# Four modulation rows of an adaptive-layernorm block: one full-precision product each, or products of upper and lower parts

### What is the reference?

```python
mod = (silu(c) @ wmod).reshape(4, 6, 1, -1)      # c: (4, 512), wmod: (512, 3072)
sa, ca, ga, sb, cb, gb = (mod[:, i] for i in range(6))
ga = (2 * (ga >= 0) - 1) * maximum(abs(ga), 0.25)
gb = (2 * (gb >= 0) - 1) * maximum(abs(gb), 0.25)
h = layernorm(x) * (1 + ca) + sa                 # x: (4, 2048, 512)
x = x + ga * attn(h)      # linear attention with elu + 1 features, output product, gelu
h = layernorm(x) * (1 + cb) + sb
return x + gb * ffn(h)    # rows and weights rounded to a 6-bit grid in blocks of 32, one product
```

### Which lines change?

Each of the four late `wmod` groups is split into an fp32r upper part (ScalarE) and a lower part (the first by VectorE, the other three by GpSimd, four subtractions each). The buffers of the output and feed-forward weights hold these parts for a while. silu(c) is split as well: its parts lie in columns 0 to 3 and 32 to 35 of a 36-column operand. A late row is now eight fp32r matmuls, and `row_in` adds the two row groups of the result in two steps. The order of work in the front is rearranged on TensorE, ScalarE, GpSimd and VectorE; at the end of chunk 4 `vv(4, 3)` moves ahead of the transposes of chunk 5.

```diff
...
+        STC = 36
+        st_hl = crow[:, 0:KB * STC].rearrange("p (k c) -> p k c", c=STC)
+        ROW_HL = ((wp_hi, wp_lo), (wd_hi, wd_lo), (wp_hi, wp_lo), (wd_hi, wd_lo))
         MOD_ROOM = ((2, wof), (5, misc), (3, wof), (4, xr))
...
             sem, ("casa_ok", "casa_cp", "col_ok", "ca1_ok", "sa_ok", "saw_ok", "saw_cp", "bias_ok", "bias_cp"))
...
             spill(0)
-            sp.wait_ge(row_ok, 1)
+            sp.wait_ge(rlo_ok, 1)
             load_wmod(2)
...
             sp.dma_start(rows_dram[:, GB, :], rows[0:NB, GB, :]).then_inc(gb_st, 16)
-            sp.wait_ge(row_ok, 3)
+            sp.wait_ge(rlo_ok, 3)
             sp.dma_start(wof[:, :, :], wo_v).then_inc(wo_ld, 16)
...
             def late_row(m):
-                grp, room = MOD_ROOM[m]
-                pe.wait_ge(wmod_ld[grp], 16)
...
+                hi, lo = ROW_HL[m]
+                pe.wait_ge(st_ok, 3)
+                pe.wait_ge(rlo_ok, m + 1)
                 pe.wait_ge(*((hlo_ok, 3), (saw_cp, 2), (saw_cp, 3), (row_cp, 2))[m])
-                mod_row(ROW_BANKS[m], room).then_inc(row_ok, 1)
+                for kb in range(KB):
+                    pe.matmul(ROW_BANKS[m][0:STC, :], st_hl[:, kb, :], hi[:, kb, :], start=kb == 0, stop=False)
+                    last = pe.matmul(ROW_BANKS[m][0:STC, :], st_hl[:, kb, :], lo[:, kb, :], start=False, stop=kb == KB - 1)
+                last.then_inc(row_ok, 1)
...
             vv(0, 1)
+            kk(0, 2)
+            vv(0, 2)
             ta(1, 0)
             ta(1, 1)
-            kk(0, 2)
-            vv(0, 2)
-            late_row(1)
+            kk(0, 3)
             ta(1, 2)
             ta(1, 3)
-            kk(0, 3)
             vv(0, 3)
             kk(1, 0)
+            late_row(1)
             vv(1, 0)
...
             kk(1, 1)
+            vv(1, 1)
             shift_columns(Q_)
-            vv(1, 1)
             late_row(2)
...
             vv(2, 0)
+            kk(2, 1)
             for kb in range(KB):
                 ffn_weight_columns(kb)
-            kk(2, 1)
             vv(2, 1)
+            kk(2, 2)
             ta(3, 0)
             ta(3, 1)
-            kk(2, 2)
             vv(2, 2)
...
             const_row(0)
+            vv(4, 3)
             ta(5, 0)
             ta(5, 1)
-            vv(4, 3)
             for j in range(BLAG, NCH):
...
                     act.wait_ge(wo_ld, 16)
+                    act.wait_ge(row_ok, 4)
                     when(act, o_done, TT * CB * m)
...
                 act.wait_ge(c_ok, NB)
+                act.wait_ge(row_ok, 4)
                 nc.scalar.activation(crow[:, :], ek[:, :], ACT.Identity).then_inc(chi_ok, 1)
...
+            def row_high(m):
+                grp, room = MOD_ROOM[m]
+                act.wait_ge(wmod_ld[grp], 16)
+                if m >= 2:
+                    act.wait_ge(row_ok, m - 1)
+                nc.scalar.activation(ROW_HL[m][0][:, :, :], room[:, :, :], ACT.Identity).then_inc(rhi_ok, 1)
...
                     when(act, wd_st, 32 * (NB - 1 - m))
+                    act.wait_ge(row_ok, 4)
                 act.wait_ge(wds_ok, i + 1)
...
             h_high(0, 3)
+            row_high(0)
             act.wait_ge(bias_cp, 3)
...
             exp_k(0, 1)
+            exp_k(0, 2)
             h_high(1, 0)
             h_high(1, 1)
-            exp_k(0, 2)
+            row_high(1)
             h_high(1, 2)
             h_high(1, 3)
+            row_high(2)
             exp_k(0, 3)
+            row_high(3)
             exp_k(1, 0)
...
             exp_k(2, 0)
+            exp_k(2, 1)
             wd_copy(0)
...
             wd_copy(3)
-            exp_k(2, 1)
             wd_high(3, 0)
...
         def _(pool):
+            def row_low(m):
+                hi, lo = ROW_HL[m]
+                pool.wait_ge(rhi_ok, m + 1)
+                for kb in range(KB):
+                    last = nc.gpsimd.tensor_tensor(lo[:, kb, :], MOD_ROOM[m][1][:, kb, :], hi[:, kb, :].bitcast(f32), ALU.subtract)
+                last.then_inc(rlo_ok, 1)
...
             rstd_a(1)
+            row_low(1)
+            row_low(2)
             rstd_a(2)
+            row_low(3)
             rstd_a(3)
...
+            def row_low():
+                dve.wait_ge(rhi_ok, 1)
+                nc.vector.tensor_tensor(wp_lo[:, :, :], MOD_ROOM[0][1][:, :, :], wp_hi[:, :, :].bitcast(f32),
+                                        ALU.subtract).then_inc(rlo_ok, 1)
...
                 r = MOD_ROWS[m]
+                by = -1.0 / D if r == CB1 else 1.0
                 dve.wait_ge(row_ok, m + 1)
-                nc.vector.tensor_scalar(rows[0:NB, r, :], ROW_BANKS[m][0:NB, :], 1.0 if r == CB1 else 0.0,
-                                        -1.0 / D if r == CB1 else 1.0, ALU.add, ALU.mult).then_inc(row_cp, 1)
+                nc.vector.tensor_scalar(rows[0:NB, r, :], ROW_BANKS[m][32:32 + NB, :], by, by if r == CB1 else 0.0,
+                                        ALU.mult, ALU.add).then_inc(row_lo, 1)
+                dve.wait_ge(row_lo, m + 1)
+                nc.vector.scalar_tensor_tensor(out=rows[0:NB, r, :], in0=ROW_BANKS[m][0:NB, :], scalar=by,
+                                               in1=rows[0:NB, r, :], op0=ALU.mult, op1=ALU.add).then_inc(row_cp, 1)
...
             nc.vector.tensor_tensor(st[:, :, :], ct[:, :, :], sg[:, 0, :, :], ALU.mult).then_inc(silu_v, 1)
+            nc.vector.memset(crow[:, :].bitcast(f32), 0.0).then_inc(st_ok, 1)
+            dve.wait_ge(silu_v, 3)
+            dve.wait_ge(st_ok, 1)
+            nc.vector.tensor_copy(st_hl[:, :, 0:NB], st[:, :, :]).then_inc(st_ok, 1)
+            dve.wait_ge(st_ok, 2)
+            nc.vector.tensor_tensor(st_hl[:, :, 32:32 + NB], st[:, :, :], st_hl[:, :, 0:NB].bitcast(f32),
+                                    ALU.subtract).then_inc(st_ok, 1)
             stats_a(0)
...
             shift_copy(K_)
+            row_low()
             shift_bias(K_, BK, BK1, 0)
+            shift_copy(V_)
+            k_of(0, 0)
+            shift_bias(V_, BV, None, 3)
+            v_of(0, 0)
+            row_in(0)
             stats_a(1)
-            shift_copy(V_)
-            shift_bias(V_, BV, None, 3)
-            k_of(0, 0)
-            row_in(0)
-            v_of(0, 0)
-            norm_a(1)
             k_of(0, 1)
             v_of(0, 1)
-            h_low(1, 0)
-            w_low(Q_)
-            h_low(1, 1)
+            norm_a(1)
             k_of(0, 2)
             v_of(0, 2)
-            row_in(1)
+            h_low(1, 0)
+            h_low(1, 1)
+            w_low(Q_)
             h_low(1, 2)
...
             k_of(1, 0)
+            row_in(1)
+            v_of(1, 0)
             norm_a(2)
             shift_copy(Q_)
-            v_of(1, 0)
-            ffn_weight(0)
+            away_from_zero(GA, 0)
             k_of(1, 1)
             v_of(1, 1)
-            away_from_zero(GA, 0)
+            away_from_zero(GB, 1)
             shift_bias(Q_, BQ, BQ1, 5)
+            ffn_weight(0)
+            h_low(2, 0)
+            h_low(2, 1)
             ffn_weight(1)
-            away_from_zero(GB, 1)
-            h_low(2, 0)
+            k_of(1, 2)
+            v_of(1, 2)
             row_in(2)
             ffn_weight(2)
-            h_low(2, 1)
-            k_of(1, 2)
-            v_of(1, 2)
-            ffn_weight(3)
             h_low(2, 2)
...
             row_in(3)
+            ffn_weight(3)
             bias_row()
+            k_of(2, 0)
+            v_of(2, 0)
             stats_a(3)
-            k_of(2, 0)
+            k_of(2, 1)
+            v_of(2, 1)
             norm_a(3)
-            v_of(2, 0)
-            k_of(2, 1)
             wd_low(3, 0)
-            v_of(2, 1)
             wd_low(3, 1)
...
```

More of the change, by code:

```diff
@@ L152, in adaln_block @@
             sem, ("casa_ok", "casa_cp", "col_ok", "ca1_ok", "sa_ok", "saw_ok", "saw_cp", "bias_ok", "bias_cp"))
-        row_ok, row_cp, row_up, rows_fin, wd_q, wd_t, wd_cp, wds_ok, wd_hi_ok, wd_lo_ok = map(
-            sem, ("row_ok", "row_cp", "row_up", "rows_fin", "wd_q", "wd_t", "wd_cp", "wds_ok", "wd_hi_ok", "wd_lo_ok"))
+        rhi_ok, rlo_ok, st_ok, row_lo, row_ok, row_cp, row_up, rows_fin, wd_q, wd_t, wd_cp, wds_ok, wd_hi_ok, wd_lo_ok = map(
+            sem, ("rhi_ok", "rlo_ok", "st_ok", "row_lo", "row_ok", "row_cp", "row_up", "rows_fin", "wd_q", "wd_t", "wd_cp", "wds_ok", "wd_hi_ok", "wd_lo_ok"))
         sta_ok, rsa_ok, xn_ok, t_done, hhi_ok, hlo_ok, k_mm, v_mm, ke_ok, k_ok, v_ok, kvs = map(
```

### Where does the old version spend its time?

How to read it: one execution, slowest core, us unless ns; L and a number is a source line. 1 busy time by engine, 2 the same in 40 slices (tenths; PEclk the granted TensorE clock), 3 DMA queues, 4 the chain that set the end, 5 groups by cost and what they waited for, 6 DMA issues and landing times.

```text
span 1016.2 us, 13517 instructions
## 1 busy us (share of the span) xinstructions
PE 986.3 (97%) x4508; PEld 791.3 (78%) x4508; DVE 816.3 (80%) x1576; ACT 587.6 (58%) x969; POOL 462.2 (45%) x439
## 2 busy tenths in 40 slices
PE   6999999999999999999999999999999999999996
PEld 2567887888888888888888888888888787787775
DVE  5677759787969879796978888797887778879895
ACT  3334567656557466555746557574656765755831
POOL 0001322644617173461717355180725446577695
PEclk9999999999999999999999999999999999999998
DMA  9738555614234352443435242363523224443111
GB/s 320 270 124 291 208 207 180 215 36 152 114 121 159 124 187 101 135 179 124 156 124 166 96 151 104 127 239 124 166 111 127 94 63 135 166 145 129 58 63 63
DMA packets 47781, 148.79 MB, mean 146 GB/s; under 512 B 4680, under 2 KB 4680, under 8 KB 37984
## 3 DMA queue, kind: packets, MB, share of 16 engines
q1 hardware_dynamic: 47712, 147.93, 40.5%
HBM read 91.25 MB, written 56.66 MB: 146 GB/s over the span
## 4 chain that ended last, share of the span: by engine, by line
PE 82%; DVE 7%; POOL 4%; issue 3%; ACT 2%; DMA 1%; SPq 0%; ACTq 0%; DVEq 0%; POOLq 0%
PE kvq_ps L384 46%; PE o_ps L384 24%; PE ta_ps L384 3%; PE ta_ps L402 3%; PE tx_ps L484 2%; PE o_ps L505 2%; POOL h L1159 1%; DVE xr L1435 1%; POOL h L1155 1%; DMA wof<-wmod 1%; DVE h L1489 1%; DMA xa<-x 1%; POOL g L1168 1%; POOL xa L1141 1%; DVE hu_lo L1443 1%
## 5 line engine op out<-in xcount | busy, mean ns | idle before, releaser
L384 PE MATMUL kvq_ps<-hu_hi,w_hi 128*128 128x512 f32 x512 | 203.2, 397 | 0.4 <-DVE ek L1395 0.4
L384 PE MATMUL kvq_ps<-hu_lo,w_hi 128*128 128x512 f32 x512 | 199.7, 390 | 0.0
L384 PE MATMUL kvq_ps<-hu_hi,w_lo 128*128 128x512 f32 x512 | 199.5, 390 | 0.0
L1141 POOL TENSOR_TENSOR g<-g,rows 128x512 f32<-128x512 f32 x52 | 73.5, 1422 | 241.1 <-ACT g L804 241.1
L1155 POOL TENSOR_TENSOR h<-h,rows 128x512 f32<-128x512 f32 x64 | 98.0, 1535 | 68.2 <-ACT h L813 68.2
L384 PEld LDWEIGHTS kvq_ps<-hu_hi,w_hi 128*128 128x128 f32 x512 | 96.1, 188 | 22.6 <-DVE ek L1385 2.1
L384 PEld LDWEIGHTS kvq_ps<-hu_lo,w_hi 128*128 128x128 f32 x512 | 96.1, 188 | 20.6
L384 PEld LDWEIGHTS kvq_ps<-hu_hi,w_lo 128*128 128x128 f32 x512 | 96.2, 188 | 19.0
L761 ACT ACTIVATE xr<-kvq_ps,b_all 128x512 f32<-128x512 f32 x64 | 43.9, 686 | 110.0 <-PE kvq_ps L384 109.7
L384 PE MATMUL o_ps<-wd_hi,xd_hi 128*128 128x512 f32 x256 | 103.5, 404 | 0.1
L384 PE MATMUL kvq_ps<-hq_hi,w_hi 128*128 128x512 f32 x256 | 101.5, 396 | 1.2 <-DVE xr L1418 1.0
(11 more groups left out here) (175 smaller groups left out, 2243.3 us busy)
## 6 DMA issues: line engine op xcount, KB each, us to landing
xa<-x SPq DMA_DIRECT2D x16, 1024.0 KB, 7.0
h_spill<-hu_hi SPq DMA_DIRECT2D x16, 1024.0 KB, 9.2
h_spill<-hu_lo SPq DMA_DIRECT2D x16, 1024.0 KB, 11.1
hq_hi<-h_spill SPq DMA_DIRECT2D x16, 1024.0 KB, 4.8
hq_lo<-h_spill SPq DMA_DIRECT2D x16, 1024.0 KB, 6.9
misc<-x SPq DMA_DIRECT2D x64, 256.0 KB, 2.7
out<-g SPq DMA_DIRECT2D x52, 256.0 KB, 2.0
rows<-mod_rows SPq DMA_DIRECT2D x16, 256.0 KB, 3.9
```

The costliest lines, as they stand in the source:

```text
L384: last = pe.matmul(psum, a, b, start=start and m == 0, stop=stop and m == len(parts) - 1)
L1141: nc.gpsimd.tensor_tensor(gt(b)[:, t, :], gt(b)[:, t, :], rows[:, GA, :], ALU.mult).then_inc(gg_ok, 1)
```

### What were the times without the change?

| | before |
|---|---|
| median of 3 runs (lowest to highest), us | 1020.46 (1019.73 to 1020.47) |
| profiled execution: own time / span, us | 1018.04 / 1016.2 |
| busy share of the span: PE, DVE, ACT, POOL | 97%, 80%, 58%, 45% |
| chain that ended last: PE, DVE, POOL | 82%, 7%, 4% |
| waits of PE in 0 to 160 us | 9.6 us for the first `wmod` group, then 0.4 and 0.3 us |
| one `row_in` on DVE (4x512), us | 0.68 |
| one upper part of a 128x2048 weight on ACT (L834), us | 1.89 to 1.91 |

### Faster or slower?

The edit hardly moved the run time (-0.4%).

| | before | after |
|---|---|---|
| median of 6 runs (lowest to highest), us | 1020.47 (1019.73 to 1020.71) | 1016.38 (1015.96 to 1016.72) |
| ratio, 95% interval | | 0.996 (0.9948 to 0.9973) |
| profiled execution: own time / span, us | 1018.04 / 1016.2 | 1015.96 / 1014.2 |
| first K product `kk(0, 0)` starts, us | 20.80 | 21.55 |
| first attention product `attn(0, 0)` starts, us | 177.35 | 175.31 |

The kernel is faster by 4.1 us, 0.4%. They are compared between two instructions that both have. From the first K product to the first attention product the kernel after needs 2.79 us less. From there to one late attention product at 886 to 889 us both need the same, 711.2 us: what the front saves is kept.

The account below looks back on a forecast made before the run. The prediction took TensorE to bound the kernel where the change acts. Rows 6.7 us plus about 1 us of idle time, 7.7, less 1.2 for waits, gave 6.5: 1020.5 - 6.5 = 1014.0 us, 8 times in 10 between 1011.8 and 1017.5.

Parts of the forecast that it names:

- 5.5 us from the rows: Four late rows on TensorE in the front: 4 x 1.68 = 6.7 us saved, before 1.2 us taken off for waits.
- 1 us from the move: TensorE at 160 to 200 us: of 1.5 us idle, about 1 back, as chunk 5's transposes wait behind a ready product.
- the gross saving: TensorE in the front: 6.7 us from four late rows and about 1 us of idle time, together 7.7 us.
- The price of a row: Eight fp32r matmuls of a late row on TensorE: 1.85 us, in place of about 3.5 us.
- 1.2 us for short waits: VectorE between some 60 and 90 us, with added work beside an earlier TensorE: 1.2 us taken off the saving.
- was nearly idle: GpSimd, nearly idle before, gets twelve subtractions of 1.42 us each, 5.7 us a row.
- The rival: Added copies and row steps on ScalarE and VectorE delay some six V products one to two us each: 1022 us; slower 0.04.

### Why was the prediction near, and where it was off?

The prediction said 1014.0 us, 6.5 us faster; it was 1016.4, 4.1 us faster, within the range. The traces show where the time went. In the front, from the first K product to the first attention product, the kernel after needs 2.8 us less. The four late rows, 1.9 us each in place of 3.5, save TensorE 7.3 us there (6.6 by their own starts; the rest was not traced to a step), but 6.2 us of this are lost again in waits for VectorE, so 1.1 us are left. The other 1.7 us come from the one V product that was moved ahead of the transposes of chunk 5. So the largest part of the net gain in the front is that move, and what keeps the cheaper rows from showing is VectorE, for which TensorE waits. The prediction had 5.5 us from the rows and 1 us from the move. That the median came near it is in part luck: the gross saving and the waits were both sized too small, which partly cancels, and the medians differ by 1.3 us more than the fronts do.

**What held, and what was sized too small.** The price of a row was forecast at 1.85 us and is 1.88. What the front saves does reach the late part: from the first attention product to a late one at 886 to 889 us both kernels need 711.2 us. The gross saving was forecast too small, 7.7 us: with the two hold-ups below removed, the way from the first K product to the transposes of the feed-forward weights is 67.2 us, against 74.5 before (after taking out the 2.75 us of a K product that now stands ahead of them), 7.3 us less in place of 6.7. The move was forecast at 1 us. The stretch that it changes, from the transposes of chunk 4 to the first attention product, takes 50.29 and 50.30 us in the two traces without it and 48.53 to 48.56 us in the six with it, so 1.7 us. Alone, in the kernel before, it gave a median of 1016.96 us, which the intervals do not tell apart from the whole change.

**The step that failed is the deduction: "1.2 us for short waits" on VectorE.** It was worked out from no row. By the starts of the traces it was about 6.2 us. Up to the transposes of the feed-forward weights the front is 2.6 us shorter instead of 7.3, so 4.7 us went to waits at 64 to 91 us; from there to the transposes of chunk 4 it loses 1.5 us more, at the wait for chunk 3's norm; and the way on to the attention product gives 1.7 us back. -7.3 + 4.7 + 1.5 - 1.7 = -2.8 us, which is what the two traces show. (The idle time in the profile, 4.8 us, is less, as it begins only at the modelled end of the matmul before a wait.) The deduction was for VectorE's added work. Three things made it larger:

- *An empty stretch ahead of the full one.* The rearranged order puts the Q weight's lower part later. The fourth `wmod` group's load waits for that part and was issued 0.4 us ahead of the load of chunk 2 of x, which then took 8.8 us to land in place of 6.2. So chunk 2 was there at 58.8 us, and VectorE had stood still for 3.3 us just before the stretch in which it has no time to spare. With this load issued first, and one exp ahead of a copy on ScalarE, the front was 1.9 us shorter; the two were not tried apart.
- *GpSimd's subtractions were not free.* The prediction put them on an engine that "was nearly idle" and priced only their own time; what they do to VectorE it put at nothing. While they ran, four gate steps of VectorE took 4.7 us in place of 2.2. With the fourth row's subtractions left out the steps were back at 2.2 us and the front 2.2 us shorter. The two hold-ups act on each other: with the load early and the subtractions kept, the norm of chunk 2 fell beside them and took 5.74 us instead of 1.90; with both removed the front was 5.0 us shorter, more than the two gains together. The Trainium skill, "SBUF — State Buffer", section "Who interferes with whom", says that a VectorE instruction that runs in a two-port mode, or reads two inputs from SBUF, needs a pair of ports that GpSimd uses too, and that whichever of the two issues second then waits until the other's instruction has finished; the trace agrees: 5.74 us for four norm steps is 1.43 us each, and the subtractions beside them took up to 1.48.
- *The norm of chunk 3 stands behind a V step now.* In the new order it begins at 101.56 us, beside GpSimd's scaling of the feed-forward weights, and takes 3.21 us in place of 1.92; TensorE waits 1.3 us for it. This wait is in the trace of every kernel with the new order of VectorE and in none with the old one, and it is as long as the norm's delay: over the five traces with the new order the norm takes 0.97 to 1.32 us more than 1.92, and TensorE waits 0.94 to 1.29 us. No run took it alone away.

**The rival was half right.** The prediction's strongest way to a slower kernel was that added work on ScalarE and VectorE makes each V product wait. The waits came, 0.2 to 1.3 us each, and took most of what the rows save, but for the reasons above. VectorE is near its limit there in any case: with half of the four rows' products left out of the kernel before, and nothing added anywhere, 7.1 us less work for TensorE gave 5.1 us, and TensorE waited 1.9 us for VectorE in one place.

**What stays open.** The traces account for 2.8 us in the front, the medians for 4.1 and, in a second comparison, 3.6 (1016.25 against 1019.81 us). Part of the rest goes with the granted clock. Of 32 timed executions of the kernel before, 20 have a mean clock of 0.993 and a median of 1019.9 us; of the other 12, at 0.995 or 0.997, nine lie between 1016.8 and 1018.0 us and three at 1019.9 to 1020.8. All 15 of the kernel after have 0.995. At 0.995 alone the medians are 1017.4 us (ten executions) and 1016.3 us (15), only 1.2 us apart. The two profiled executions that were compared above both have 0.995. Why the kernel before has the lower clock so often, and the kernel after never had it, no run shows.

### What carries over to other kernels?

When TensorE is full and its neighbour is nearly so, price a saving by the neighbour's slack in that very stretch, and look for empty time of the neighbour just ahead of it: a load queued one place too late left VectorE empty for 3.3 us there. Work moved to an idle GpSimd is not free for VectorE if both work from SBUF (four gate steps took 4.7 us in place of 2.2); beside VectorE's steps that read PSUM, or beside its empty time, it did not delay VectorE here. And try the moves that only reorder two products, so that one which is ready goes ahead of one that waits, by themselves first: this one was worth 1.7 us, more than the new rows brought net (1.1 us).

### What did the runs show of the hardware?

- VectorE and GpSimd hold each other up instruction by instruction, and either may lose. With GpSimd's subtractions under way, four norm steps of 128x512 took 5.74 us in one order; in the other they took 1.90 us and one subtraction took 3.07 us in place of 1.28. Steps on 4 partitions suffer as much as full ones (0.67 to 1.76 us). The step at 63.10 us that adds a row from PSUM to one from SBUF kept its 0.68 us beside a subtraction, and so did the statistics of chunk 2, with one input from SBUF (2.47 us beside subtractions with the load early). The Trainium skill, "SBUF — State Buffer", section "Who interferes with whom", excepts VectorE instructions with at most one SBUF input outside the two-port modes; the 0.68 us and the 2.47 us agree.
- The first matmuls of an execution run at one of two paces, their starts about 0.85 or about 0.43 us apart, and for how many of them the slow one lasts differs between executions. The first row, by the timelines of the kernel before and of the kernel before with one product moved, has the same eight matmuls and takes 5.04 and 6.47 us:

```profile
9.57 5.04 PE L505 MATMUL o_ps<-wof,st 128*4 128x512 f32 x8 [9.57 <-DMA wof<-wmod]
```

```profile
9.65 6.47 PE L505 MATMUL o_ps<-wof,st 128*4 128x512 f32 x8 [9.65 <-DMA wof<-wmod]
```

- The granted clock can differ between two executions of one kernel behind the same wait. In both traces of the kernel after TensorE waits 2.5 us for VectorE at about 845 us and 2.1 us at about 885 us. In the first execution the clock stays at 1.00 (2.4 GHz) behind the first wait and falls behind the second; in the second execution it is the other way round. 0.78 and 0.77 are means of the two levels, 1.00 and 0.5 (1.2 GHz). The late attention product stands right behind the second wait, so the way to it from the first one took 712.8 us in the second execution and 711.2 in the first. In the traces with the load early and with both hold-ups removed, whose mean clock is 0.993, it falls behind both waits (0.83 in 840 to 850 us in both, and again 0.66 and 0.82 in 885 to 890 us). The stretches, first and second execution:

```profile
850.00:855.00 5.00, 5.00 (x24) 4.14 (x23) 5.00 (x9) 1.20 (x2) 4.37 (x4) 1.00 0.90 313
885.00:890.00 5.00, 3.50 (x11) 2.80 (x12) 5.00 (x15) 0.00 (x0) 2.14 (x2) 0.77 0.44 183
```

```profile
850.00:855.00 5.00, 5.00 (x19) 4.02 (x18) 5.00 (x10) 0.60 (x1) 4.37 (x4) 0.78 0.77 271
885.00:890.00 5.00, 2.90 (x13) 2.05 (x12) 5.00 (x14) 0.36 (x1) 1.70 (x3) 1.00 0.42 172
```
